# Quantised linear layer at the end of a four-phase kernel: bf16 transposes back, one pass fewer in the quantisation, and another order of the two

### What does this kernel compute?

```python
def _L1_ffn_ref(x, packed_weight, weight_scale, bias):   # x: (8, 4096, 1024)
    enc = (packed_weight[None, :] >> shifts[:, None] & 3).reshape(-1)[:n]
    w = (enc.astype(jnp.float32) - 1.0).reshape(OUT_F, IN_F) * weight_scale
    act_scale = 127.0 / jnp.maximum(jnp.max(jnp.abs(x), axis=-1, keepdims=True), 1e-05)
    x_dq = jnp.clip(jnp.round(x * act_scale), -128.0, 127.0) / act_scale
    return jnp.einsum('bsi,oi->bso', x_dq, w) + bias

x = x + _L1_ffn_ref(_layernorm(x, axis=-1), ...)
```

### Which lines change?

- The clip is no longer an instruction of its own. Its lower half (`max -128`) goes into the multiplication before the cast, its upper half (`min 127`) into the multiplication after it.
- That last multiplication writes bf16, into two new tiles `xqb` of 128x1024 that alternate, rather than f32 in place.
- The transposes back are bf16 ones, with the bf16 identity, into bf16 views of the same PSUM regions (`Tfb`).
- The copies out of them have `chain=False`: they wait for their transpose alone, not for the VectorE instruction before.
- The transposes and copies of tile `ti - 1` are put behind the quantisation of tile `ti`, and those of tile 3 at the end, rather than all 32 behind tile 3.

```diff
+        xqb = [sb(f"p4_xqb{i}", [128, 1024], BF16) for i in range(2)]
...
+        Tfb = [self.pW0.bitcast(BF16)[:, 2048:2176],
+               self.pW1.bitcast(BF16)[:, 2048:2176]]
...
+            xqb_pe = getattr(self, "_p4_xqb_pe", [0, 0])
+
+            def bwd(ti):
+                xq = xqb[ti % 2]
+                for dc in range(NDC):
+                    p.trans(Tfb[dc % 2], xq[:, dc * 128:(dc + 1) * 128],
+                            self.ident_bf[:],
+                            waits=[(ve, qdone[ti]), (ve, tf_war[dc % 2])],
+                            inc=pe)
+                    xqb_pe[ti % 2] = pe.n
+                    p.vcopy(qfm[:, dc * 512 + ti * 128: dc * 512 + (ti + 1) * 128],
+                            Tfb[dc % 2], waits=[(pe, pe.n)], inc=ve,
+                            chain=False)
+                    tf_war[dc % 2] = ve.n
...
-                p.ts(tmi, tmi, ascol[:], None, ALU.mult,
+                p.ts(tmi, tmi, ascol[:], -128.0, ALU.mult, ALU.max,
                      waits=[(sc, as_sc)], inc=ve)
                 p.vcopy(qint[:], tmi, inc=ve)
                 p.vcopy(tmi, qint[:], inc=ve)
-                p.ts(tmi, tmi, -128.0, 127.0, ALU.max, ALU.min, inc=ve)
-                p.ts(tmi, tmi, invcol[:], None, ALU.mult, inc=ve)
+                xq = xqb[ti % 2]
+                p.ts(xq[:], tmi, 127.0, invcol[:], ALU.min, ALU.mult,
+                     waits=[(pe, xqb_pe[ti % 2])] if xqb_pe[ti % 2] else [],
+                     inc=ve)
                 qdone[ti] = ve.n
-            for ti in range(4):
-                for dc in range(NDC):
-                    p.trans(Tf[dc % 2],
-                            xtm[:, ti * 1024 + dc * 128: ti * 1024 + (dc + 1) * 128],
-                            self.ident_f32[:],
-                            waits=[(ve, qdone[ti]), (ve, tf_war[dc % 2])], inc=pe)
-                    p.vcopy(qfm[:, dc * 512 + ti * 128: dc * 512 + (ti + 1) * 128],
-                            Tf[dc % 2], waits=[(pe, pe.n)], inc=ve)
-                    tf_war[dc % 2] = ve.n
+                if ti > 0:
+                    bwd(ti - 1)
+            bwd(3)
+            self._p4_xqb_pe = xqb_pe
```

### Where does the old version spend its time?

One profiled execution on the slowest core, in us unless ns is written; L12 is line 12 of the kernel. 1 busy time (PEld: TensorE's weight loads), 2 busy tenths in 40 slices (PEclk: granted clock), 3 DMA queues, 4 the chain that ended last, 5 costly groups with the idle time before them and its releaser, 6 DMA issues.

```text
span 5978.9 us, 49744 instructions; the slowest of 8 cores (5954.3 to 5978.9 us)
## 1 busy us (share of the span) xinstructions
PE 3682.4 (62%) x14770; PEld 1375.5 (23%) x14770; DVE 1995.7 (33%) x4579; ACT 1746.1 (29%) x1790; POOL 79.8 (1%) x142
## 2 busy tenths in 40 slices
PE   3376676676676506888888885666666661445445
PEld 0011121111121102333333332233333330112112
DVE  5613213213213102222122221344444445565565
ACT  2275675675675511111111110111111110101111
POOL 0000000000000010000000000000000000000000
PEclk6566766775766658999999997777777775556656
DMA  2100000000000350111110013000000000100100
GB/s 85 42 1 29 29 1 29 29 1 29 29 0 29 77 129 16 43 43 43 43 36 17 32 43 95 0 29 29 29 29 29 29 15 21 56 29 29 57 28 29
DMA packets 73461, 206.66 MB, mean 35 GB/s; under 512 B 5618, under 2 KB 9714, under 8 KB 71154
## 3 DMA queue, kind: packets, MB, share of 16 engines
q1 hardware_dynamic: 51570, 120.63, 6.3%
q0 software_dynamic: 21632, 82.85, 4.5%
HBM read 152.08 MB, written 67.11 MB: 37 GB/s over the span
## 4 chain that ended last, share of the span: by engine, by line
PE 49%; DVE 23%; ACT 13%; issue 8%; DMA 6%; DVEq 1%; ACTq 0%; SPq 0%; POOL 0%; POOLq 0%
PE pW L76 33%; PE p L76 11%; ACT p_ate L96 5%; ACT p_ato L96 5%; DVE sqb L123 3%; DVE p_xn L123 3%; PE pW L86 3%; PE p L86 2%; DVE p_ato L123 1%; DVE p_ate L123 1%; DVE p_osb L128 1%; DVEq L165 1%; DVE p_vtm L128 1%; DMA p_x1col<-SCR 1%; DMA p_wl<-w0d 1%
## 5 line engine op out<-in xcount | busy, mean ns | idle before, releaser
L76 PE MATMUL pW<-p_xn,p_kc 64*128 64x512 bf16 x2304 | 699.4, 503 | 283.3 <-ACT p_ato L96 139.8
L96 ACT ACTIVATE p_ate<-pW 128x1536 bf16<-128x1536 f32 (+2 forms) x408 | 561.6, 1377 | 602.7 <-PE pW L76 584.5
L96 ACT ACTIVATE p_ato<-pW 128x1536 bf16<-128x1536 f32 (+2 forms) x408 | 561.6, 1377 | 41.0 <-PE pW L76 6.7
L76 PE MATMUL p<-p_ate,p_vc 128*64 128x512 bf16 x1152 | 476.8, 546 | 136.4 <-DVE p_ato L123 136.2
L79 PE MATMUL p<-p_ato,p_vc 128*64 128x512 bf16 x1152 | 482.8, 546 | 11.0 <-ACT p_ato L96 10.5
L123 DVE TENSOR_TENSOR p_x1c<-p_xc,p 64x512 f32<-64x512 f32 x128 | 87.7, 685 | 1071.2 <-PE p L79 1064.1
L76 PE MATMUL pW<-p_xn,p_wg 128*128 128x512 bf16 x1536 | 376.1, 389 | 103.8 <-DVE p_xn L123 103.8
L76 PE MATMUL pW<-p_xn,p_wq 128*128 128x512 bf16 x1536 | 350.2, 393 | 103.6 <-DVE p_xn L123 103.6
L76 PE MATMUL p<-p_h,p_wd 128*128 128x512 bf16 x1536 | 341.8, 379 | 69.2 <-DVE p_xres L123 61.1
L76 PE MATMUL pW<-p_xn,p_wu 128*128 128x512 bf16 x1536 | 364.0, 380 | 0.0
L76 PEld LDWEIGHTS pW<-p_xn,p_kc 64*128 64x128 bf16 x2304 | 160.0, 106 | 800.0 <-issue 762.8
(11 more groups left out here) (129 smaller groups left out, 3805.7 us busy)
## 6 DMA issues: line engine op xcount, KB each, us to landing
p_xcol<-XIN SPq DMA_DIRECT2D x8, 2048.0 KB, 11.4
p_xc<-XIN SPq DMA_DIRECT2D x8, 2048.0 KB, 11.1
SCR<-p_x1c POOLq DMA_DIRECT2D x8, 2048.0 KB, 13.0
p_x1col<-SCR SPq DMA_DIRECT2D x8, 2048.0 KB, 10.0
p_xres<-SCR SPq DMA_DIRECT2D x64, 256.0 KB, 2.8
SCR<-p_xres POOLq DMA_DIRECT2D x64, 256.0 KB, 2.4
p_x2col<-SCR SPq DMA_DIRECT2D x8, 2048.0 KB, 8.7
SCR<-p_x2col POOLq DMA_DIRECT2D x8, 2048.0 KB, 7.5
```

The source lines that it names most:

```text
L76: fn = lambda e, o=out, l=lhsT, r=rhs, s1=start, s2=stop: e.matmul(o, l, r, start=s1, stop=s2)
L96: lambda e, o=out, i=in_, f=func, k=kw: e.activation(out=o, in_=i, func=f, **k), waits, inc)
```

### How long did it take before?

| | us |
|---|---|
| median of 3 runs (5979.85 to 6238.47) | 5981.3 |
| the profiled execution | 5980.43 |
| its span, slowest core (5954.3 to 5978.9 over the cores) | 5978.9 |
| PE busy | 3682.4 (62%) |
| DVE busy | 1995.7 (33%) |
| ACT busy | 1746.1 (29%) |
| DVE busy in 5110 to 5970 us, where phase 4 does its chunks | 498.98 of 860 |
| PE busy in the same stretch | 424.47 of 860 |
| mean granted TensorE clock, all of the span | 0.720 |

### What was predicted before the run?

The prediction took each chunk as one serial chain of VectorE's quantisation, then transposes and copies through two PSUM regions. From 5981 us it took 26 for the clip and 40 for the transposes: 5915 us, range 5890 to 5945.

### Did it help?

The kernel now needs 1.3% less time.

| | before | changed |
|---|---|---|
| median, us | 5984.23 (10 runs) | 5910.75 (9 runs) |
| the profiled execution, us | 5980.43 | 5901.24 |
| its span, slowest core, us | 5978.9 | 5899.7 |

The ratio of the times is 0.9871, 95% interval [0.9855, 0.9887]: 1.3% faster, 77 us of 5984 (68 to 87 by the interval). Executions in which one die ran slower are in the medians and left out of the ratio.

What follows compares the result with a forecast made beforehand.

Steps and rivals of the forecast that it cites:

- The clip's pass: In each tile's quantisation on VectorE: dropping this 0.80 us pass saves 26 us over 4 tiles x 8 chunks.
- The loop of two PSUM regions: In the transposes back: a bf16 transpose of 110 to 130 ns sheds 0.32 us or more, to 0.37 us each or below.
- The unchained copies: VectorE's copies out of PSUM with data ready: a start every 0.40 us chained, put at 0.36 us unchained.
- The transposes of a chunk: The 32 transposes back: about 11.7 us a chunk for 16.8, giving 40 us over 8 chunks.
- the new order: Transposes put between tiles' quantisations: 2 us at most, as VectorE runs both parts and only two transposes can go ahead.
- The clock: TensorE's clock, 0.50 during transposes and the first 4.9 us of matmuls: sparser transposes lose nothing.
- The way to a slower kernel: Output matmuls all at low clock, 0.41 us for 0.26, costing 62 us; copies stay at 0.53 us: 6017 us.

### Why was the prediction right, and which of its terms were not?

The forecast was 5915 us (5890 to 5945) and 1.1% faster; measured were 5910.75 us and a ratio of 0.9871. **The main cause is that a chunk's quantisation and its transposes back are one serial chain between VectorE and TensorE, and the change shortens it by 9.6 us:** from a chunk's first maximum to its first output matmul 43.80 us became 34.16 (mean of 8 cores), and the period of a chunk 107.92 became 98.38, times 8 = 76 us of the measured 77. Runs that did or undid one part each gave, for 8 chunks: the clip's pass 26 us (done alone), bf16 30 us (some 19 from TensorE's transposes and 10 from VectorE's copies, by a run that kept f32 in PSUM only), the unchained copies 17 us, the order 6 us. The first was measured by adding it, the others by taking them back; that adds up to 79, near enough to 76 to say that the parts hardly overlap.

- **The clip's pass, said to give 26 us: right.** A tile takes 5.88 us for 6.67. The kernel before with this part alone ran at 0.9957, 26 us less. The two multiplications that took over the clip kept their 753 ns, and writing bf16 cost nothing.
- **The loop of two PSUM regions, said to go from 1.06 us a pair to about 0.73: right in size, wrong in its reasons.** It went to 0.74. But I gave the whole 0.32 us to TensorE, by taking a bf16 transpose at a quarter of the f32 one's 446 ns (110 to 130 ns); it took 267 ns, 0.18 less. The copy gave 0.07 more (220 ns for 292, because it now reads bf16 from PSUM; with f32 kept in PSUM alone the pair took 0.81 us) and unchaining another 0.07 (with the copies chained again it also took 0.81 us). I had left the faster copy out. That the three parts add up to the 0.32 us that one was to give is luck. The trace of the kernel before had the answer: its first phase runs this very loop in bf16, with 267 ns a transpose, 222 ns an unchained copy and 0.74 us a pair.
- **The unchained copies: 0.36 us each where the data is ready, too long as VectorE's own limit.** I had read 0.40 us from start to start of two chained ones. Unchained, two ready copies started 0.13 us apart (0.35 us for both, 0.22 each), chained in bf16 0.33 us. The loop gave 0.37 us a copy, so its agreement with 0.36 is luck too. Small per copy, unchaining was worth 17 us: with the chain put back the kernel took 5920.43 us, ratio 0.9897, a pair 0.81 us. Beyond the loop it lets the first copy behind a pass, three times a chunk, start before that pass ends.
- **The transposes of a chunk, said to take 11.7 us, and the new order, said to bring "2 us at most": the term that was off.** I took 32 x 0.37 us; they took 10.5. With the old order put back they took 11.8 (35.28 us less four tiles of 5.87), so the whole miss is the order. It lets the first pairs of three tiles be transposed under the next tile's passes, where the old order did that for one. By the timeline that is about 0.96 us a chunk, 8 us in all; the other 0.18 us of the 1.12 that the old order cost are pairs of copies that started late, for a reason that stays open. Net of a higher clock behind it the old order cost 0.78 us a chunk, 6 us in all. The transposes' gain came to 51 us where I had 40, and that is the distance from the forecast 66 us to the measured 77.
- **The clock, said not to turn it: held, from a chunk that was not typical.** I read the low level for the first 4.9 us of matmuls from one chunk (0.52). Over all chunks and cores the kernel before was granted 0.62 there in the mean, the changed one 0.57. The time from the first output matmul to the next layer-norm broadcast rose from 30.42 to 30.63 us, 2 us in 8 chunks. Sparser transposes are not shown to be the reason: the fold of the clip alone, with the transposes as before, already had 0.60 and 30.60 us.
- **The way to a slower kernel (matmuls at the low clock throughout, copies held at 0.53 us by hand-offs): did not come.** Neither half did: behind their first 4.98 us the matmuls of the chunk looked at had 0.99, and the copies went to 0.37 us. The price of 0.26 us a matmul in that path is the window's 13.80 us over its 53 matmuls, waits included; TensorE's busy time was 0.23 us each.

By the Trainium skill, "PSUM — Partial Sum Buffer", section Specifications (TRN2), VectorE takes 2-byte elements two at a time, 0.52 ns each for 1.04, in an instruction that has this mode (`tensor_copy` is one), where the output and every tensor input have them side by side. For 128 elements that would be an estimated 67 ns off the copy. The traces agree: 72 ns from the kernel before to the changed one (292 to 220), 66 ns from the run with f32 in PSUM only (286 to 220).

By the Trainium skill, "TensorE: Matmul & The Clock Gate", Part 4: PE-mode transpose, a 128x128 bf16 transpose took about 275 ns in a kernel and is mostly latency. The trace agrees on the figure, 267 ns. With the f32 row's 446 ns that figure would have made TensorE's term an estimated 0.17 us, not 0.32.

### What carries over to other kernels?

Where two engines pass small tiles back and forth through two buffers, add up the loop of one buffer (transpose, hand-off, copy, hand-off) and ask of each part what a change does to it. Before you scale a small instruction's time by a ratio (the quarter taken here was 110 to 130 ns, the instruction took 267), look for the same instruction elsewhere in the trace: here it stood in another phase. Dropping a needless wait on an engine's own last instruction can be worth as much as a faster instruction, and when work is regrouped, count how often the first items of a group get ready under other work. Effects of 5 to 10 us in 5900 don't show in timed runs here; the period of a repeated stage, averaged over cores, shows them. Average over the stage's repetitions too before reading a clock: one chunk had 0.50 where the mean was 0.57.

### What did the runs show of the hardware?

- VectorE instructions that don't wait for each other overlap: two bf16 copies of 220 ns each took 0.35 us together, two f32 ones of about 290 ns 0.48 us, and the first starts before the pass in front of it ends. Chained, 0.10 to 0.11 us pass between the end of one and the start of the next.
- A bf16 transpose of 128x128 took 267 ns at the low clock for 446 ns in f32, and a plain bf16 matmul against the identity 266 ns.
- The clock granted in the first 5 us of a chunk's output matmuls went from 0.50 to 0.80 from chunk to chunk of one kernel, behind transposes that all ran at 0.50. Its mean over chunks and cores went from 0.57 to 0.66 over the kernels, and the time from the first output matmul to the next broadcast from 30.65 to 30.30 us with it. It doesn't go by how the transposes are grouped: 32 in a row had 0.62 (before), 0.60 (the clip's fold alone) and 0.66 (old order), groups of 8 had 0.57 (changed) and 0.66 (f32 in PSUM only). What it goes by was not isolated.
- In some chunks one pair of copies started 0.2 to 0.4 us late, at the same place on all 8 cores: in the old order four times in 8 chunks, in the changed kernel never. The cause is open.
